# A recurrent step that gets its gate inputs from ScalarE instead of TensorE in steps 4 to 13, and another order of the weight bound, scale and casts in steps 0 to 3

**Profiler page.** How to read it: one execution, slowest core, us unless ns; L and a number is a source line. 1 busy time by engine, 2 the same in 40 slices (tenths; PEclk the granted TensorE clock), 3 DMA queues, 4 the chain that set the end, 5 groups by cost and what they waited for, 6 DMA issues and landing times.

```text
span 260.4 us, 8965 instructions; the slowest of 8 cores (254.2 to 260.4 us)
## 1 busy us (share of the span) xinstructions
PE 195.9 (75%) x3698; PEld 128.2 (49%) x3698; DVE 175.6 (67%) x518; ACT 148.6 (57%) x357; POOL 109.0 (42%) x236
## 2 busy tenths in 40 slices
PE   0399978999999867887877777776565555977690
PEld 0134324555566656676766666655444443433340
DVE  0024588786767877465788886576788877698851
ACT  2002941456746666477677776686778636568810
POOL 0030222334444563235556556545565663557100
PEclk9999979999999999799999999999999999899798
DMA  6999999200000444400005546000000000000011
GB/s 154 309 316 307 283 333 266 87 4 3 4 3 3 165 164 164 164 5 0 6 4 165 164 164 244 5 0 4 3 3 3 3 1 3 0 0 0 0 43 48
DMA packets 6349, 23.38 MB, mean 90 GB/s; under 512 B 528, under 2 KB 920, under 8 KB 5152
## 3 DMA queue, kind: packets, MB, share of 16 engines
q1 hardware_dynamic: 5984, 22.61, 26.9%
q10 hardware_dynamic: 320, 0.15, 0.3%
HBM read 22.24 MB, written 0.52 MB: 87 GB/s over the span
## 4 chain that ended last, share of the span: by engine, by line
PE 33%; POOL 19%; issue 18%; DVE 17%; ACT 5%; DMA 4%; POOLq 0%; DVEq 0%; SPq 0%; ACTq 0%
PE banks L542 12%; PE banks L594 6%; POOL room_a L384 6%; POOL share_old L374 5%; POOL hcur L395 5%; DVE change_flat L1007 5%; PE banks L569 4%; DMA stage<-w_ih 4%; PE banks L663 3%; PE banks L578 2%; DVE change_hi L1011 2%; PE banks L571 1%; DVE share_new L992 1%; DVE gates L972 1%; PE banks L645 1%
## 5 line engine op out<-in xcount | busy, mean ns | idle before, releaser
L594 PE MATMUL banks<-whh_hi,change_hi 128*32 128x256 f16 x848 | 33.6, 277 | 35.1 <-DVE change_hi L1011 35.0
L542 PE MATMUL banks<-stage 128*32 128x384 f32 x512 | 48.9, 517 | 11.7 <-DMA stage<-w_ih 10.5
L797 ACT ACTIVATE reset<-banks 128x128 f32<-128x128 f32 x53 | 14.7, 278 | 57.0 <-PE banks L594 57.0
L374 POOL TENSOR_TENSOR share_old<-update,hcur 128x128 f32<-128x128 f32 x52 | 23.7, 456 | 49.6 <-ACT update L799 47.3
L395 POOL TENSOR_TENSOR hcur<-share_new,share_old 128x128 f32<-128x128 f32 x56 | 25.4, 454 | 44.1 <-DVE change_flat L1007 41.5
L594 PEld LDWEIGHTS banks<-whh_hi,change_hi 128*32 128x32 f16 x848 | 18.6, 96 | 47.5 <-DVE change_hi L1011 43.5
L542 PEld LDWEIGHTS banks<-stage 128*32 128x32 f32 x512 | 15.7, 114 | 30.7 <-issue 28.7
L979 DVE TENSOR_TENSOR banks<-banks,reset 128x128 f32<-128x128 f32 x48 | 14.3, 298 | 20.7 <-ACT reset L797 20.5
L919 ACT ACTIVATE raw<-raw,at 128x1024 f32<-128x1024 f32 (+1 forms) x23 | 27.0, 1176 | 0.0
L912 ACT ACTIVATE late<-raw 128x1024 f32<-128x1024 f32 (+2 forms) x19 | 24.2, 1271 | 0.0
L802 ACT ACTIVATE keep_new<-update,sc 128x128 f32<-128x128 f32 x56 | 22.5, 402 | 1.8
(11 more groups left out here) (161 smaller groups left out, 369.3 us busy)
## 6 DMA issues: line engine op xcount, KB each, us to landing
raw<-w SPq DMA_DIRECT2D x12, 1024.0 KB, 5.8
stage<-w_ih SPq DMA_DIRECT2D x4, 768.0 KB, 11.9
stage<-w_hh SPq DMA_DIRECT2D x3, 768.0 KB, 17.3
stage<-x_t SPq DMA_DIRECT2D x2, 512.0 KB, 14.2
gains<-g SPq DMA_DIRECT2D x1, 1024.0 KB, 25.9
stage<-w_hh SPq DMA_DIRECT2D x2, 384.0 KB, 20.3
gains<-g SPq DMA_DIRECT2D x2, 256.0 KB, 25.5
stage<-x_res SPq DMA_DIRECT2D x1, 512.0 KB, 7.3
```

The lines of the kernel that those rows point to most:

```text
L374: pool.tensor_tensor(share_old[:, :], update, before, ALU.mult).then_inc(old_done, 1)
L542: return pe.matmul(x_home(i)[tile(j), P:], xT[:, i // (STEPS // 2), k, tile(i % (STEPS // 2))], wih[:, k, j, :], start=(k == 0), stop=(k = ...
L594: last = pe.matmul(all_sums(t)[tile(j), HN:UPDATE, :], state[:, tile(k)], w[:, k, j, 0:2 * P], start=False, stop=False, skip_group_check=True)
```

**Starting point.**

- time, median of 3 runs: 261.41 us (260.84 to 262.26)
- profiled execution, its time: 262.37 us
- span of its slowest core (core 1): 260.4 us (cores 254.2 to 260.4)
- TensorE (PE) busy: 195.9 us, 75%
- VectorE (DVE) busy: 175.6 us, 67%
- ScalarE (ACT) busy: 148.6 us, 57%
- GpSimd (POOL) busy: 109.0 us, 42%

**Task.**

```python
def cell(h, x):                       # scanned over 512 time steps
    gi = x @ W_ih + b_ih
    gh = h @ W_hh + b_hh
    i_r, i_z, i_n = jnp.split(gi, 3, axis=-1)
    h_r, h_z, h_n = jnp.split(gh, 3, axis=-1)
    r = jax.nn.sigmoid(i_r + h_r)
    z = jax.nn.sigmoid(i_z + h_z)
    n = jnp.tanh(i_n + r * h_n)
    h_new = (1.0 - z) * n + z * h
...
xq = _act_quant(_rmsnorm(x, g))       # tokens to 8 bits
wq = _ternary_quant(w)                # round(tanh(w / mean|w|)) * arctanh(mean|w|)
...
x = x + linear3(silu(linear1(hs)) * linear2(hs))
```

**Modification.** In steps 4 to 13 the gates are put into PSUM by one ScalarE activation after the tanh of the step before, with C as its scale, and no longer by TensorE. Since the products then add to what ScalarE wrote, each of the four banks is set once, ahead of that, by a matmul with zeros (`set_bank`, 128x512 bf16). The first sum of absolute values moves ahead of step 0 and the other two move one step forward; the bound of the weights moves ahead of VectorE's work for step 2, the scales into that step's wait for the tanh, `take_x` of inputs 2 and 3 one step forward, and the casts behind the state of step 3. Each engine now casts two of the four blocks of `whh_hi` (before: VectorE two and a half, ScalarE one and a half). On TensorE the two small matmuls of the bound come between parts of input 6, and the first half of input 7 comes behind the gates of step 3. Aside from this GpSimd clears the zeros, and one semaphore is saved.

```diff
@@ -81,6 +81,7 @@
     RING = 3
     AHEAD = 8
     TOGETHER = 4
+    ACT_PUTS = range(4, 14)
     G3 = 3 * P
 
     ctx = ExitStack()
...
@@ -215,8 +216,8 @@
         (first_ps, update_ps, turned_ps, reset_done, update_done, cand_done, inner_a, inner_done, keep_done, new_done, flat_done,
          change_done, change_a, low_done, old_done, less_done, h_full, base_kept, gates_kept, hist_done, shift_ps,
          start_done) = STEP_SEMS
-        rest_ps, table_set, xn_scaled, carry_in, by_c_done, whh_hi_act, whh_hi_dve = (
-            sem(n) for n in ("rest_ps", "table_set", "xn_scaled", "carry_in", "by_c_done", "whh_hi_act", "whh_hi_dve"))
+        rest_ps, gates_put, banks_set, table_set, xn_scaled, carry_in, by_c_done, whh_hi_act, whh_hi_dve = (
+            sem(n) for n in ("rest_ps", "gates_put", "banks_set", "table_set", "xn_scaled", "carry_in", "by_c_done", "whh_hi_act", "whh_hi_dve"))
 
         settled_sb, all_settled, count_sb, pass_ended, pe_go, act_go, pool_go, hist_ready = (
             sem(n) for n in ("settled_sb", "all_settled", "count_sb", "pass_ended", "pe_go", "act_go", "pool_go",
...
@@ -352,6 +353,7 @@
 
         @block.gpsimd
         def _(pool):
+            pool.memset(late[:, 0:OW // 2], 0.0)
             for i, value in enumerate((1.0 / D, 1.0 / H, EPS, -0.5, 0.0, ROUND, 1.0, -1.0)):
                 last = pool.memset(kconst[:, i:i + 1], value)
             last.then_inc(const_done, 1)
...
@@ -542,18 +543,25 @@
                 return pe.matmul(x_home(i)[tile(j), P:], xT[:, i // (STEPS // 2), k, tile(i % (STEPS // 2))], wih[:, k, j, :], start=(k == 0),
                                  stop=(k == KC - 1), skip_group_check=True)
 
-            def x_matmuls(i, part):
+            def x_matmuls(i, part, first=0, end=KC * KC):
 
                 if part != 1:
                     at_least(pe, x_sb, x_before(i))
                 if i == STEPS // 2 and part != 1:
                     pe.wait_ge(x_in, 32)
                 half = X_MATMULS // 2
-                these = {None: range(X_MATMULS), 0: range(half), 1: range(half, X_MATMULS)}[part]
+                these = {None: range(first, end), 0: range(half), 1: range(half, X_MATMULS)}[part]
                 for m in these:
                     last = x_matmul(i, m // KC, m % KC)
-                if part != 0:
+                if part != 0 and these[-1] == X_MATMULS - 1:
                     last.then_inc(x_ps, 1)
+
+            def set_bank(i):
+
+
+                zeros = late[:, 0:OW // 2].bitcast(BF16)
+                pe.matmul(bank[i][:, :], zeros[:, 0:P], zeros[:, :], start=True, stop=True, skip_group_check=True)\
+                    .then_inc(banks_set, 1)
 
             def put_gates(t, c):
 
...
@@ -565,10 +573,11 @@
                 else:
                     at_least(pe, gates_kept, c.stored(t - 2))
                 s = place(t) if c is main_count else t
+                started = c is not main_count or t >= ACT_PUTS[-1]
                 by = by_c if c is main_count and t < BASE + STEPS else identf
-                pe.matmul(all_sums(t)[:, HN:UPDATE, :], by[:, :], gates[:, s, 0:2 * P], start=True, stop=False,
+                pe.matmul(all_sums(t)[:, HN:UPDATE, :], by[:, :], gates[:, s, 0:2 * P], start=started, stop=False,
                           skip_group_check=True)
-                pe.matmul(sums(t, UPDATE), by[:, :], gates[:, s, quarter(UPDATE)], start=True, stop=False,
+                pe.matmul(sums(t, UPDATE), by[:, :], gates[:, s, quarter(UPDATE)], start=started, stop=False,
                           skip_group_check=True)
 
             def update_products(t, state, w):
...
@@ -581,8 +590,7 @@
 
             def whh_block(k):
 
-                for made, n in (((whh_hi_dve, 1),), ((whh_hi_dve, 2),), ((whh_hi_dve, 3), (whh_hi_act, 2)),
-                                ((whh_hi_act, 1),))[k]:
+                for made, n in (((whh_hi_dve, 1),), ((whh_hi_dve, 2),), ((whh_hi_act, 1),), ((whh_hi_act, 2),))[k]:
                     pe.wait_ge(made, n)
 
             def first_products(t, state, w, started=True):
...
@@ -702,16 +710,20 @@
                     pe.wait_ge(small_in, 64)
                     pe.matmul(shift_bank[:, :], b_to_in, b_in, start=True, stop=True, skip_group_check=True)\
                         .then_inc(bias_ps, 1)
-            for i in range(TOGETHER, AHEAD - 1):
+            for i in range(TOGETHER, AHEAD - 2):
                 x_matmuls(i, None)
+            x_matmuls(AHEAD - 2, None, 0, KC)
             to_row(rowm[:, KC:KC + 1], max_done, 2)
+            x_matmuls(AHEAD - 2, None, KC, 2 * KC)
             everywhere(P + 1, 2)
-            x_matmuls(AHEAD - 1, 0)
+            x_matmuls(AHEAD - 2, None, 2 * KC, 4 * KC)
             pe.wait_ge(by_c_done, 1)
             pe.wait_ge(hn_sb, 1)
             for t in range(BLIND - 1, MAIN):
                 s, mode = place(t), kind(t)
                 if mode != "blind":
+                    if t in ACT_PUTS:
+                        pe.wait_ge(gates_put, t - ACT_PUTS[0] + 1)
                     pe.wait_ge(change_done, main_count.inputs(t))
                     first_products(t, change_hi[:, t % RING, :], whh_hi, t > BLIND).then_inc(first_ps, 1)
                     update_products(t, change_hi[:, t % RING, :], whh_hi).then_inc(update_ps, 1)
...
@@ -727,12 +739,22 @@
                     update_products(t - 1, change_hi[:, (t - 1) % RING, :], whh_lo).then_inc(rest_ps, 1)
                 for job in x_parts(t)[0:1]:
                     x_matmuls(*job)
-                if t + 1 < MAIN:
+                if t == BLIND - 1:
+                    pe.wait_ge(const_done, 1)
+                    pe.wait_ge(x_sb, BLIND + 1)
+                    for i in (2, 3, 1):
+                        set_bank(i)
+                if t == BLIND:
+                    pe.wait_ge(x_sb, BLIND + 2)
+                    set_bank(0)
+                if t + 1 < MAIN and t + 1 not in ACT_PUTS:
                     put_gates(t + 1, main_count)
                 if t > LAST:
                     turn_rows(t - 1, main_count)
                 if s == STEPS - 1 and t + 1 < MAIN:
                     shift(t + 1)
+                if t == BLIND - 1:
+                    x_matmuls(AHEAD - 1, 0)
                 for job in x_parts(t)[1:]:
                     x_matmuls(*job)
                 if t == TOKENS:
...
@@ -804,6 +826,17 @@
                 added, cand = candidate_of(mode)
                 act.activation(cand, added, ACT.Tanh, scale=scale).then_inc(cand_done, 1)
 
+            def put_gates(t):
+
+
+                act.wait_ge(hn_sb, 1)
+                act.wait_ge(x_sb, t + 1)
+                act.wait_ge(banks_set, 4)
+                at_least(act, rest_ps, main_count.stored(t - 2))
+                at_least(act, gates_kept, main_count.stored(t - 4))
+                act.activation(all_sums(t), gates[:, place(t), 0:G3].rearrange("p (g n) -> p g n", g=3), ACT.Identity,
+                               scale=C).then_inc(gates_put, 1)
+
             def keep_rows(t, s, c):
 
                 act.wait_ge(turned_ps, c.kept(t))
...
@@ -897,14 +930,18 @@
                 if t == BLIND:
                     act.wait_ge(scales_done, 1)
                     act.wait_ge(total_done, KC - 1)
-                    for k, j in ((3, slice(0, KC)), (2, slice(0, KC // 2))):
+                    for k, j in ((2, slice(0, KC)), (3, slice(0, KC))):
                         act.activation(whh_hi[:, k, j, :], whh_raw[:, k, j, :], ACT.Identity, scale=W_SCALE)\
                             .then_inc(whh_hi_act, 1)
                     act.wait_ge(scales_done, 2)
                     act.reg_load(inv_c, INV_C[0:1, :].bitcast(I32))
+                if t == 0:
+                    total_weight(0)
                 step(t, kind(t), main_count)
-                if t < BLIND:
-                    total_weight(t)
+                if t + 1 in ACT_PUTS:
+                    put_gates(t + 1)
+                if t + 1 < BLIND:
+                    total_weight(t + 1)
                 for i, n, m, size in abs_groups(t):
                     for load in range(m * LOADS // PIECES, (m + size - 1) * LOADS // PIECES + 1):
                         act.wait_ge(raw_in[load], 16 * i + 16)
...
@@ -1309,7 +1346,10 @@
                 dve.tensor_tensor(C, W_SCALE, H_SCALE, ALU.mult).then_inc(scales_done, 1)
                 dve.wait_ge(scales_done, 1)
                 dve.tensor_scalar(by_c[:, :], identf[:, :], C, None, ALU.mult).then_inc(by_c_done, 1)
-                for k, j in ((0, slice(0, KC)), (1, slice(0, KC)), (2, slice(KC // 2, KC))):
+
+            def cast_weights():
+
+                for k, j in ((0, slice(0, KC)), (1, slice(0, KC))):
                     dve.tensor_scalar(whh_hi[:, k, j, :], whh_raw[:, k, j, :], W_SCALE, None, ALU.mult)\
                         .then_inc(whh_hi_dve, 1)
                     if k == 0:
...
@@ -1320,25 +1360,29 @@
                 s, mode = place(t), kind(t)
                 if t == 0:
```

(31 more changed lines are left out.)

**Outcome.** Faster: a run takes 2.7% less time than it did.

The changed kernel takes 254.25 us (median of 4 runs, 254.01 to 254.93), the kernel before in the same comparison 261.84 us (4 runs, 260.84 to 264.10). The ratio (without the run of 264.10 us) is 0.9727, 95% interval 0.9687 to 0.9766: 2.7% less, some 7.1 us. The forecast was 256.6 us with a range of 254.6 to 259.3.

What follows compares the result with a forecast made beforehand. TensorE was taken to bound the steps whose gates move, with VectorE nearly as full. Gains of 1.0 + 0.5 + 2.0 + 1.5 = 5.0 us gave about 256.6 us, range 254.6 to 259.3.

Steps and rivals of the forecast that it cites:

- steps 4 to 8: Early steps: VectorE nearly full, so steps 4 to 7 shrink about 0.25 us each, the handing-over step perhaps 0.5 more.
- steps 9 to 12: After the splits, the four-engine chain and VectorE's copies set the length: gains of 0.4, 0.8, 0.3, 0.5 us, 2.0 in all.
- the start: Before step 3: bound begins some 2.5 us earlier; with zeros and gates ahead of step 3, 1.5 us gain taken.
- behind step 14: After step 14 everything hangs on the steps themselves, so the whole gain of 5.0 us reaches the end.
- The limit before: Steps where ScalarE takes over the gates: TensorE bounds the old kernel, working without a pause, 4.23 us a step.
- the handing over of the passes: Step that hands over to the next pass, where TensorE's gates stand before the shift: perhaps 0.5 us more gain.
- Step 3 and step 13: Step 3 gains nothing, waiting for inputs being taken; step 13 keeps its gates for step 14 on TensorE.
- the full clock would be kept: At the start TensorE idles less, so it should keep the full clock; gates took 1.22 us there, 0.70 later.
- The feared case: TensorE at half clock before step 3 and in steps 4 to 13, ScalarE's gates late: 263 us; slower had 0.05.

**Why the prediction came out near the edge of its range.**

**The main cause.** The kernel became 7.1 us faster (ratio 0.9727), and I had forecast 5.0. Two parts of the change carry it, and each was run alone. Before, TensorE was the engine that set the length of the early steps, and putting the gates held it for 0.85 us of each; with the gates on ScalarE, steps 4 to 13 shorten from 40.26 to 36.06 us, 4.2 us; alone the gates did the same (36.07). The earlier weight bound shortens steps 0 to 2 from 15.96 to 13.55 us, 2.4 us; alone 2.5. Behind step 14, 0.47 us is given back. That makes 6.1 us on cores that nothing disturbs. Against the forecast of 5.0, steps 4 to 8 gave 0.9 more, steps 9 to 12 gave 0.2 less, the start gave 0.9 more, and 0.5 was lost behind step 14, which the forecast held at nothing. That the whole lands near the range is in part luck: two terms were too small, and their misses add up. A slip of 0.2 us lies in the forecast itself: 261.41 less 5.0 is 256.4, and not 256.6.

**The limit before: right.** I took TensorE for the limit of steps 4 to 6 (4.23 us each), as it works there without a pause. With one more pass of 0.75 us on VectorE in each of three such steps, the kernel before took the same 21.57 us from step 4 to step 9.

**Steps 4 to 8: right in kind, wrong in size.** I said that VectorE, filled for 3.98 of 4.23 us, would leave 0.25 us a step to gain in steps 4 to 7, and 0.5 more at the handing over of the passes: 1.5 us in all. Steps 4 to 8 gained 2.4 (21.57 to 19.17). The step that failed is VectorE's need. Its 3.98 us held the addition of the input gate at 0.55 us, and that length belongs to the order of events: GpSimd's product of the update gate and the state starts 0.06 us before it. The kernel before, step 6, core 1:

```profile
54.74 0.46 POOL L374 TENSOR_TENSOR share_old<-update,hcur 128x128 f32<-128x128 f32 x1 [1.51 <-ACT update L799]
54.80 0.55 DVE L984 TENSOR_TENSOR inner<-inner,gates 128x128 f32<-128x128 f32 x1
```

Once TensorE is quicker, VectorE comes late to the step, the product is nearly over, and the same addition takes 0.29 us. Issue also overlaps: the next work starts before the pass ahead has ended by its record. The addition accounts for 0.26 of the 0.35 us between the two figures, and the overlap at the end of the split for 0.08. So VectorE needs 3.63 us: the changed kernel's steps 5 and 6 have that length, and the kernel before with the extra pass had 3.63 + 0.66. VectorE is the new limit: three extra passes made the changed kernel's three steps 2.5 us longer. What was mis-sized is the limit's cost and not its place. The rows agree with the Trainium skill, "SBUF — State Buffer", section "SBUF: two separate sides": VectorE and GpSimd share a port pair under an exclusive lock, and of a VectorE instruction with both inputs in SBUF and a GpSimd one that reads SBUF the one that starts second waits for the other. The addition that reads two SBUF tiles starts second and goes from 0.29 to 0.55 us (0.26 us of waiting, where the product's record runs on for 0.40), while VectorE's product with one input in PSUM took 0.28 us in the changed kernel in the midst of GpSimd's. Step 7 gained 0.82 us by itself, where I had 0.25 and 0.5.

**Step 3 and step 13: right.** No gain was expected in either: 5.46 and 5.47 us, 3.58 and 3.58 us.

**Steps 9 to 12: right in sum, wrong in step 9.** I counted 0.4, 0.8, 0.3 and 0.5 us, 2.0 in all; it was 0.15, 0.70, 0.41 and 0.53, 1.8 in all. The miss is in step 9, where I said that ScalarE's work fits beside its passes: the put of 0.59 us stands ahead of ScalarE's longest pass over the weights, 1.89 us, and ScalarE itself is the limit. With that longest pass moved to step 5, step 9 became 0.38 us shorter (3.80 to 3.42, both at a clock of 0.87) and steps 4 to 8 stayed as they were. With the gates of steps 10 to 13 given back to TensorE, steps 10 to 12 went back to their old lengths in full (4.75, 4.28 and 4.27 us at that clock).

**The start: right in kind, too small.** I took the bound to begin 2.5 us earlier, and 1.5 us to be left of it after the zeros and the gates. The bound began 2.9 us earlier, and 2.4 us were left. The term that failed is the cost of zeros and gates: I laid it on the path. TensorE has time for it while VectorE casts the weights; the products of step 3 wait for the second cast, and in the new order the zeros cost 0.11 us. In the old order it hangs on the clock. With ScalarE's gates and the old order, TensorE idles ahead of the bound's matmul; on five of six cores its granted clock then falls (0.72 from 32 to 38 us on one, where the zeros take 1.46 us for 0.82), and steps 0 to 2 are 0.62 us longer; on the sixth it stays 1.00, and they are no longer than before. That the full clock would be kept was right: it was 1.00 from 28 to 36 us on all eight cores, where the bound's matmul stands among input matmuls. Of the 2.4 us some 0.3 are this clock: in the kernel before, steps 0 to 2 took 15.67 us on the two cores that kept it and 15.91 to 15.98 on the others.

**Behind step 14: mostly right, with two small things that I did not see.** The shortening does reach the end. But 0.10 and 0.37 us come back in steps 15 and 28 on every core. In step 28 of the changed kernel VectorE's instruction for the change of the state starts 0.46 us after GpSimd's last input to it is there (at 121.64 + 0.52), here core 1:

```profile
121.64 0.52 POOL L386 TENSOR_TENSOR room_a<-share_old,base 128x128 f32<-128x128 f32 x1
...
122.62 0.29 DVE L1044 TENSOR_TENSOR change_flat<-share_new,room_a 128x128 f16<-128x128 f32 x1 [0.53 <-POOL room_a L386]
```

In step 28 of the kernel before, core 0, the same pair stands 0.09 us apart:

```profile
129.69 0.52 POOL L384 TENSOR_TENSOR room_a<-share_old,base 128x128 f32<-128x128 f32 x1
...
130.30 0.29 DVE L1007 TENSOR_TENSOR change_flat<-share_new,room_a 128x128 f16<-128x128 f32 x1 [0.16 <-POOL room_a L384]
```

The releaser named had long been done. With the new start order and all gates on TensorE the two gaps are there; with ScalarE's gates and the old start, and with three more VectorE instructions in steps 4 to 6 of the changed kernel, they are gone. So they go with the order and number of VectorE's own instructions ahead of them; by what mechanism stays open.

**The rest of the 7.1 us.** About 1 us is more than the undisturbed steps explain. In the kernel before, TensorE sometimes stops in steps 14 to 19 with nothing to wait for, and is then granted half its clock, core 1 (the last row: length, busy us and instructions of PE, PEld, DVE, ACT, POOL, then the granted clock, the DMA share and GB/s):

```profile
102.85 0.28 PE L578 MATMUL banks<-whh_lo,change_hi 128*32 128x128 f16 x7
104.52 0.50 PE L578 MATMUL banks<-whh_lo,change_hi 128*32 128x128 f16 x9 [1.38 <-issue]
```

```profile
104.50:108.00 3.50, 3.48 (x53) 2.65 (x57) 0.66 (x3) 0.49 (x3) 0.58 (x2) 0.52 0.79 281
```

That made steps 14 to 19 take 21.7 us and not 18.6 on the slowest core. In the profiled runs 9 of 20 cores at the high clock lost 1 us or more there where TensorE puts all gates, and 0 of 18 where ScalarE puts those of steps 4 to 13. The changed kernel has such a stop too, but elsewhere and rarer (core 0, steps 6 and 7: 3.3 us). That the stops moved is shown; why they come is not, and so it is not settled whether this share would last through another change. That they make up the 1 us in the slowest of eight cores is likely and not shown: in the two profiled executions the slowest core has a stop of like size before (3.1 us) and after (3.3 us), and of the 7.3 us between their spans 2.4 are an earlier start of step 0, which differs by up to 3.7 us among the cores of one run. The feared case, a clock that falls because TensorE is less busy in steps 4 to 13, did not come: the granted clock was 1.00 from 36 to 78 us on core 1.

**What to carry to other kernels.**

When the limiting engine is relieved, the next engine's need can't be read off as its busy time: an instruction that is long because another engine's meets it on a shared resource may be short once the order of events has shifted, so compare its length in steps where the two do not meet. Where an engine takes over work in every step, look for the step in which its own longest pass follows: there the gain is lost, and moving that pass to a step with slack brings it back (0.38 us here, at a clock of 0.87). For a metric of the slowest core, look at which cores carried rare stops, before the steps are given all the credit.

**What the runs showed of the hardware that was not expected.**

- An addition of two 128x128 float32 tiles in SBUF on VectorE took 0.29 us alone and 0.55 us when GpSimd's product (0.46 us) had started 0.06 us ahead. The other way round GpSimd paid: 0.68 us for the same product when VectorE's split was running, and a VectorE pass of 0.75 us took 0.95.
- Ten ScalarE writes of 128x384 float32 into PSUM banks that a matmul with zeros had set once were added to by later matmuls started with no reset; each took 0.57 to 0.59 us, where TensorE needed 0.85 us of a step.
- VectorE paused 0.10 and 0.37 us in steps 15 and 28 on all eight cores, with the inputs that the profile names already there, and three more VectorE instructions in steps 4 to 6 took the pauses away.
- TensorE paused 0.8 to 2.2 us in the middle of a run of like matmuls on single cores, and on one of them its granted clock was 0.52 over the 3.5 us that followed a pause of 1.38 us.
- After the same idle time of 1.5 us of TensorE, one of six cores kept a granted clock of 1.00 and the other five fell, to 0.72 to 0.79 over 6 us.
